# A graph network: edge lists loaded on another queue, and one more tile of value rows taken from SBUF

### Which function is being tuned?

```python
h = relu(layernorm(x))
for i in range(3):                       # relu between the layers
    mean = segment_sum(h[src], dst) * inv_deg[:, None]
    h = h @ W_self[i] + mean @ W_neigh[i] + b[i]
x = x + h
h = relu(layernorm(x))
V = h @ Wv + bv
s = einsum('nhc,nhc->nh', h @ Wq + bq, h @ Wk + bk) / sqrt(HEAD_DIM)
a = softmax over the edges of each dst of leaky_relu(s[src] + s[dst])   # with self loops
attn = segment_sum(V[src] * a, dst)
x = x + batch_norm(ff(batch_norm(h + attn @ Wo + bo)))
```

### What does the change do?

The eight DMAs of the edge lists (`dst` and `src` into `raw_i`) leave SyncE's queue, where they stood between the first x load and the other five, and become the first work of ScalarE, ahead of its norms. The copies of the padding come last among them. LATE_T rises from 4 to 5: `vs_early` is complete after 44 tiles and not 45, and for the first five blocks the rows of the last five tiles come out of SBUF. The one-hot matrices for that (`early_ends`) grow from 20 to 25 blocks of 512 columns and reach into the space of `onehot_v`; each of the 20 products becomes five matmuls and not four.

```diff
--- before.py
+++ after.py
@@ -37,7 +37,7 @@
 SPAN = 5
 RAW = SLOTS
 LATE = 4
-LATE_T, EARLY_B = 4, 5
+LATE_T, EARLY_B = 5, 5
 
 
 def gnn_kernel(nc, x, src, dst, sage_w, sage_b, Wq, bq, Wk, bk, Wv, bv, Wo, bo, W1, b1, W2, b2,
@@ -146,7 +146,7 @@
         early_src = arena[:, o_second:o_second + EARLY_B * BE].bitcast(I32)
         early_ends = arena[:, o_second + EARLY_B * BE:o_second + (1 + LATE_T) * EARLY_B * BE].rearrange(
             "p (b t e) -> p b t e", b=EARLY_B, t=LATE_T)
-        assert (1 + LATE_T) * EARLY_B * BE <= BB * BJ * RW and o_ring <= o_second and o_second + EARLY_B * BE <= o_ring + ring_words
+        assert (1 + LATE_T) * EARLY_B * BE <= BB * BJ * RW + BJ * P and o_ring <= o_second and o_second + EARLY_B * BE <= o_ring + ring_words
         assert EARLY_B <= SLOTS and EARLY_B * BJ * RW <= (NT - 3) * D
         HW = BB + 2
         runs = place(6 * HEADS * HW)[0:1]
@@ -322,19 +322,24 @@
 
         EDGE_DMAS, END_DMAS = 8, 8
 
+        def edges_scalar(act):
+
+            whole, rest = E // BE, E % BE
+            for k, of in ((0, dst), (1, src)):
+                rows = of[0:whole * BE].rearrange("(b e) -> b e", e=BE)
+                act.dma_start(raw_i[:, k, 0, :], rows[0:HB]).then_inc(edges_in, 16)
+                act.dma_start(raw_i[0:HB - 1, k, 1, :], rows[HB:NB - 1]).then_inc(edges_in, 16)
+                act.dma_start(raw_i[HB - 1:HB, k, 1, 0:rest], of[whole * BE:E].rearrange("(a e) -> a e", a=1)).then_inc(edges_in, 16)
+            act.wait_ge(pads_made, 3)
+            for k in range(2):
+                act.dma_start(raw_i[HB - 1:HB, k, 1, rest:BE], pads[:, 2 * k, rest:BE]).then_inc(edges_in, 16)
+
         def setup_sync(sp):
 
             sp.dma_start(raw_idx[:].rearrange("p (b j) -> p b j", j=BJ),
                          src[0:RAW * BE].rearrange("(b p j) -> p b j", p=P, j=BJ)).then_inc(raw_in, 16)
             load_x(sp, 0)
             sp.wait_ge(pads_made, 3)
-            whole, rest = E // BE, E % BE
-            for k, of in ((0, dst), (1, src)):
-                rows = of[0:whole * BE].rearrange("(b e) -> b e", e=BE)
-                sp.dma_start(raw_i[:, k, 0, :], rows[0:HB]).then_inc(edges_in, 16)
-                sp.dma_start(raw_i[0:HB - 1, k, 1, :], rows[HB:NB - 1]).then_inc(edges_in, 16)
-                sp.dma_start(raw_i[HB - 1:HB, k, 1, 0:rest], of[whole * BE:E].rearrange("(a e) -> a e", a=1)).then_inc(edges_in, 16)
-                sp.dma_start(raw_i[HB - 1:HB, k, 1, rest:BE], pads[:, 2 * k, rest:BE]).then_inc(edges_in, 16)
             norm_x_sync(sp)
             for to, of in first_dmas:
                 sp.dma_start(to, of).then_inc(const_in, 16)
@@ -2059,6 +2064,7 @@
 
         @block.scalar
         def _(act):
+            edges_scalar(act)
             norm_rows_scalar(act)
             sage_scalar(act, 0)
             batch_tables_scalar(act)
```

### What does the profiler show before the change?

One profiled execution on the slowest core, in us unless ns is written; L12 is line 12 of the kernel. 1 busy time (PEld: TensorE's weight loads), 2 busy tenths in 40 slices (PEclk: granted clock), 3 DMA queues, 4 the chain that ended last, 5 costly groups with the idle time before them and its releaser, 6 DMA issues. The chain is left out here.

```text
span 6433.6 us, 80037 instructions
## 1 busy us (share of the span) xinstructions
PE 4168.2 (65%) x16078; PEld 2748.4 (43%) x16169; DVE 2138.3 (33%) x6078; ACT 486.7 (8%) x1111; POOL 3003.7 (47%) x3154
## 2 busy tenths in 40 slices
PE   3666767766766676666666666667355556556589
PEld 2444444444444444444444444444334444344354
DVE  4222222222222222222333333333144454545562
ACT  2000000000000000000000000000010010100112
POOL 4454555555555555545444444443545444445300
PEclk9887888888888878887788878788667777777799
DMA  4222222223222222222222222223433333333221
GB/s 144 89 84 80 75 83 84 86 71 98 81 77 83 88 69 87 84 69 85 85 88 90 88 86 88 87 88 93 117 89 96 93 97 94 96 94 98 85 94 40
DMA packets 284764, 563.70 MB, mean 88 GB/s; under 512 B 104605, under 2 KB 176100, under 8 KB 279658
## 3 DMA queue, kind: packets, MB, share of 16 engines
q0 software_dynamic: 150528, 414.45, 22.2%
q10 hardware_dynamic: 69660, 88.65, 4.1%
q1 hardware_dynamic: 64462, 59.39, 3.0%
HBM read 487.19 MB, written 73.45 MB: 87 GB/s over the span
## 5 line engine op out<-in xcount | busy, mean ns | idle before, releaser
L757 POOL DMA_INDIRECT arena<-h_table,idx_v x2292 | 2175.5, 949 | 2179.1 <-SPq L775 1509.4
L891 PE MATMUL banks<-arena 128*128 x5856 | 1751.2, 441 | 1169.0 <-DVE arena L836 572.7
L891 PEld LDWEIGHTS banks<-arena 128*128 128x128 f32 x5856 | 1197.7, 215 | 1645.7 <-issue 1447.1
L836 DVE TENSOR_SCALAR arena<-iota_t,dst_e 128x128 f32<-128x128 f32 x2928 | 838.6, 301 | 2289.8 <-remote 1044.0
L1276 POOL DMA_INDIRECT arena<-vs_table,idx_v x764 | 747.4, 978 | 812.1 <-SPq L1361 554.9
L1494 PE MATMUL banks<-arena 128*128 x1952 | 634.2, 482 | 229.0 <-issue 155.0
L894 PE MATMUL banks<-zeros 128*128 128x512 bf16 x2352 | 704.5, 416 | 7.4 <-issue 3.5
L1494 PEld LDWEIGHTS banks<-arena 128*128 128x128 f32 x1952 | 431.0, 233 | 417.8 <-issue 323.2
L1838 DVE SCALAR_TENSOR_TENSOR arena<-iota_n,tile_base,dst_e 128x256 f32<-128x256 f32 x488 | 228.3, 483 | 541.0 <-remote 352.7
L894 PEld LDWEIGHTS banks<-zeros 128*128 128x128 bf16 x2440 | 261.5, 107 | 278.6 <-issue 83.5
L1014 ACT ACTIVATE lhs<-banks 128x512 f32<-128x512 f32 x147 | 87.8, 597 | 3714.0 <-PE banks L905 1590.1
(11 more groups left out here) (265 smaller groups left out, 2749.3 us busy)
## 6 DMA issues: line engine op xcount, KB each, us to landing
arena<-h_table,idx_v POOLq DMA_INDIRECT x2292
arena<-dst_dram SPq DMA_DIRECT2D x14, 1792.0 KB
arena<-vs_table,idx_v POOLq DMA_INDIRECT x764
h_table<-arena ACTq DMA_DIRECT2D x11, 1024.0 KB
h_early<-arena ACTq DMA_DIRECT2D x10, 1024.0 KB
vs_table<-arena ACTq DMA_DIRECT2D x49, 132.0 KB
x_dram<-arena ACTq DMA_DIRECT2D x49, 128.0 KB
hln_dram<-arena ACTq DMA_DIRECT2D x49, 128.0 KB
```

Source lines behind the costliest of these rows:

```text
L757: pool.indirect_dma_start(ring[:, s * BJ + j, 0:width], None, table, bass.IndirectOffsetOnAxis(idx_v[:, half, n * BJ + j:n * BJ + j + 1], ...
L836: dve.tensor_scalar(onehot[:, j, :], iota_t[:], dst_e[:, bass.ds(b * BJ + j, 1)], None, ALU.is_equal).then_inc(W["onehot_made"], 1)
L891: pe.matmul(agg[:, 0:D + 1], onehot[:, j, :], ring[:, (b % SLOTS) * BJ + j, 0:D + 1], start=False, stop=False).then_inc(W["onehot_used"], 1)
```

### How fast was the old version?

| | |
|---|---|
| median of 3 runs | 6445.69 us (6437.57 to 6447.85) |
| profiled execution | 6435.4 us, span 6433.6 us |
| mean granted TensorE clock | 0.802 |
| PE busy | 4168.2 us (65%) |
| GpSimd (POOL) busy | 3003.7 us (47%) |
| DVE busy | 2138.3 us (33%) |
| ACT busy | 486.7 us (8%) |
| DMA | 563.70 MB, mean 88 GB/s |

### What did the forecast say?

The prediction took two short stages, the start and the attention stage, to shift all that follows: +7 - 4 = +3 us, with a small allowance down, gave 6447 us, 8 times in 10 between 6428 and 6463.

### What happened to the run time?

About level: a run takes 0.21% more time than it did.

| | before | after |
|---|---|---|
| median of 38 runs | 6445.18 us | 6456.85 us |
| ratio after/before | | 1.0021, 95% interval 1.0013 to 1.0030 |
| span of the profiled execution | 6433.6 us | 6473.5 us |

The change makes the kernel 0.21% slower, 14 us by the ratio (8 to 19); one execution of the kernel before took 12567.3 us and is left out of the ratio. The two profiled executions lie 40 us apart, more than the medians do, since single runs of either kernel spread over some 50 us. What follows therefore compares stretches that repeat from trace to trace, and not the two spans.

The account below looks back on a forecast made before the run.

Parts of the forecast that it names:

- the term for the attention stage: Attention stage: first gathers begin 7 us earlier, so VectorE's stall on the last tiles may end earlier; 4 us counted saved.
- my three chances: Whole kernel: 0.23 faster, 0.56 within 0.2%, 0.21 slower.
- My way to slower: Start and drain: lists and x share by bytes, lists land near 45 us, the drain gains nothing; 6460 us.
- That the lists would land later, by 7 us: Start of the kernel: x shares the crowded DMA engine with the lists; an estimated 7 us of delay, passed on whole.
- whether lists and x share by bytes (up to 18 us) or by packets (half of that): Start: a sixteenth of x, 0.4 MB, on the lists' engine adds up to 18 us by bytes, half by packets.
- That the first gathers would start 7 us earlier: Attention stage: first gathers waited for tile 44's store; with tile 43's, issued at 4485.63, they can begin 7 us earlier.
- That this alone is off the path: Attention stage: the earlier gathers alone save nothing, as GpSimd later waited 17.08 us for the last value rows.
- That the stall of the third layer's drain (the last tiles' work behind its sums) would end earlier with the gathers, saving 4 us: Last tiles: VectorE's 12.18 us stall to 4517.35 may end earlier if the gathers end 7 us earlier; 4 us saved.
- That the added matmuls and comparisons would fit in before the other 36 gathers end: Attention stage: twenty more matmuls and five more comparisons, some 7 us, fit before the other 36 gathers end.

### Why was the prediction right in part, and where it failed?

The kernel became slower because both halves of the change lengthen a path that everything waits for. The lists cost 7 us at the start. In the attention stage the late rows (what the first five blocks want of the last tiles, added out of SBUF) are added in full 13 to 18 us later with five late tiles than with four, and the second softmax starts 12 to 21 us later. Measured alone against the kernel before, the lists gave 1.0009, the tile 1.0015, each with an interval that holds no change, and both together 1.0021, 14 us. I had said 6447 us, 3 us up by my sum, with a range of 6428 to 6463 us; it was 6456.85 us. That it lies in the range owes to the range's width of 35 us: the term for the attention stage had the wrong sign, and "slower", which came, just past 0.2%, had the smallest of my three chances, 0.21. My way to slower, 6460 us, in which the drain gains nothing, was nearer, but it too left out the chain of added work.

- **That the lists would land later, by 7 us: right, mechanism and size.** VectorE first used them at 38.97 us and not 32.00, and the first tile of the first layer moved from 75.9 to 82.9 us. The packets of two copies of 97 rows of 2 KB run one after the other, as on one DMA engine, and on the other queue the x loads share that engine: its list packets fell from 8 to 5 or 6 per us, in turn with packets of x. I had left open whether lists and x share by bytes (up to 18 us) or by packets (half of that); it was by packets. That my 7 us came out to the us is partly luck, as I had only taken a value below both. With 97 rows copied as 96 and 1, on the same queue, the lists were used at 11.66 us.
- **That the first gathers would start 7 us earlier: off by one.** They came 7.2 us after the end of the third layer's sums and not 13.2, 6 us earlier. That this alone is off the path was right: GpSimd then waited 26.39 us for the last value rows, where it had waited 17.08.
- **That the stall of the third layer's drain (the last tiles' work behind its sums) would end earlier with the gathers, saving 4 us: wrong, in sign too.** I read a stall of 12.18 us that ended near the gathers' end as one that lasts until they end. It lasts until 32 to 38 us after the end of the sums whether they start at 7 or at 13 us; with the early start it begins one tile sooner. In three of three traces with the early start tile 46 was projected at 35.6 us, in five of five with the late one at 20.3 to 21.3 us. The last tile, 48, was projected at 49.0 to 49.8 us with the early start and at 41.6 to 46.5 us with the late one, and the full table was ready for its first gather at 57.8 to 58.3 us and at 50.2 to 55.1 us. With all the work of LATE_T 5 and the old start of the gathers it was 55.0 us, and the last addition came 5 us earlier than with the early start.
- **That the added matmuls and comparisons would fit in before the other 36 gathers end: wrong, and the step that cost most.** The chain of comparisons, products and additions had no such room in the kernel before. The last of those gathers was issued at 4582.44 us and the last addition ran at 4604.51 us; the first softmax (4604.97 us) and the next batch of gathers (4605.76 us) started behind it. I looked only at its first part, where TensorE made the first products at 1.87 us each, and took the rest to go on at that pace; but VectorE stood still for 10 and then 21 us before the last thirteen additions. Computing every product of the kernel before twice moved the last addition by 34 us and the time by 37 us (21 to 52). Smaller shifts passed on less surely: with 20 of the 100 matmuls left out the last addition came 4.5 us earlier, and the second softmax did not.
- **The size of the added work.** From the first comparison to the last addition it took 81 us with LATE_T 5 (80.2 and 82.2) and 71 us with 4 (67.7 to 72.6). With 20 of the 100 matmuls left out it was 75.2 us. So of the 16 us by which the last addition is later some 6 are matmuls, 4 the comparisons (2 us by their rows, 9.99 us for 8.01) and what lies between, and 6 the longer drain, of which the old start of the gathers took back 3. These shares are differences of one to three traces each, good to a few us. My 7 us for matmuls and comparisons was near their size; it was the overlap that wasn't there.

The sum of both parts by the traces, 7 and some 16 us, is above the 14 us of the times, and above the 19 us to which their interval reaches. Either part of it is absorbed further on or the few traces overstate it; single runs spread too widely to tell. From the end of the sums to the end of the kernel the three traces with four late tiles took 1951.6, 1955.0 and 1971.6 us, and the two with all of the fifth and the early start 1972.2 and 1980.7. What also stays open: the pauses of VectorE, ScalarE and TensorE in the unrolled code that runs beside the gathers. The profile names no engine or transfer that ends most of them, and their length varies from trace to trace. That the engines wait for their instructions was not tested; in the kernel before one packet of the instruction queues started in VectorE's first long pause (at 4558.3 us), none in the second and one just behind it (at 4585.6 us), which settles nothing.

### What carries over to other kernels?

Look at the number of rows in a DMA before its queue: two small copies of 97 rows kept VectorE waiting until 32 us in this kernel, and moving them beside the x loads made it 39 us, while splitting off one row brought them in at 11.66 us. Of the 27 us gained there 14 reached the first tile, and the time was 0.9985 of before, with an interval (0.9968 to 1.0002) that just holds no change. Before giving more work to a side chain "because it runs beside gathers", find its last instruction in the trace and what starts right behind it; here ScalarE's first softmax and a wait of 22 us on GpSimd already hung on it. Work that starts earlier but off the path can still slow what is on it.

### What did the runs show of the hardware that was not expected?

- While the copies of 97 rows ran, the queues held up the engines that issued to them: ScalarE was held for 17.16 us by the issue of a copy of 160 words, and its first square root came at 24.87 us and not at 7.13, though its input was ready at 13.76 us. With 97 rows copied as 96 and 1 the same issue took 0.31 us. SyncE's x loads took 41.88 us to issue and 22.02 us with that split.
- Two queues that need the same DMA engine take turns by packets and not by bytes: from 18 to 26 us 48 packets of x (1 KB) and 45 of the lists (2 KB) started in turn, and x fell to 6 packets per us on all engines together, where it had up to 270 with the lists ahead of it on its own queue.
- While gathers run, engines in unrolled code pause, mostly with nothing to wait for in the profile: 8 to 28 us at a time on VectorE in the drain and in the additions of the late rows, and on TensorE repeated pauses of 1.5 to 2.2 us between matmuls of 0.6 us. The same code ran at 2.33 us per product of five matmuls when the gathers had stopped. Stretches without pauses occur beside the gathers too (1.87 us per product of four at 4546 to 4550 us before), so that the gathers cause the pauses is not shown.
